# Attention scores from two fp32r parts on 64-row tiles in place of three bf16 parts on 72 rows

## The edit

q and k are split into two fp32r parts (a 12-bit part and the rest) in place of three bf16 parts. That gives four products of parts, or 32 rows for the matmuls of the maxima; with one cleared row (so that the extra row of ones counts for nothing there) they use 33, and 35 with the two rows of the maximum. Two heads lie side by side, on partitions 0 to 63 and 64 to 127, and each matmul reads one half. Successive maxima fills alternate between the halves, and the two matmuls of a score pair use one half each. The permuted copies of the weights, the third part (GpSimd) and a ScalarE pass are gone. Parts are stored with more and smaller transfers (25 per batch in place of 7), and a group is loaded with 8 in place of 9. The maximum's chain has three operations in place of five. The v matmuls, the exponentials and the reductions keep their counts and shapes.

```diff
 QH = N // 2
 QT = QH // P
 UNITS = GROUPS * 2
-PARTS = 3
+PARTS = 2
 PROD = PARTS * PARTS * D
-ROWS = PROD + PARTS
+SROWS = PROD + 1
+ROWS = SROWS + PARTS
+HALF = P // 2
+PAIRS = HG // 2
 VW = D + 1
 HID = 512
 HC = HID // P
 STAGES = int(math.log2(HID))
 EPS = 1e-5
-ONES_BF16 = float(np.array([0x3F803F80], np.uint32).view(np.float32)[0])
 ROT = (0, 1, 7)
-MW = 96
+MCOLS = HG * QT * PARTS
 LEAD = 12
 STEPS = KT
 TB = 512
...
                          w_con, b_con, down_b, out):
-    q_dram = nc.dram_tensor("q_parts", (GROUPS, PARTS, D * HG, N), BF16, kind="Internal").ap()
-    k_dram = nc.dram_tensor("k_parts", (GROUPS, PARTS, D * HG, N), BF16, kind="Internal").ap()
+    q_dram = nc.dram_tensor("q_parts", (GROUPS, PARTS, 2 * D, 2, PAIRS, QH), FP32, kind="Internal").ap()
+    k_dram = nc.dram_tensor("k_parts", (GROUPS, PARTS, 2 * D, PAIRS, N), FP32, kind="Internal").ap()
     v_dram = nc.dram_tensor("v_ones", (GROUPS, P, KT * HG * VW), FP32, kind="Internal").ap()
     o_dram = nc.dram_tensor("o_sums", (GROUPS, 2, HG * VW, QH), FP32, kind="Internal").ap()
...
         rstd = sb("rstd", [P, 2, KT])
-        qx = sb("qx", [P, 2, 2, HG, QH], BF16)
-        kx = sb("kx", [P, 2, HG, N], BF16)
+        qx = sb("qx", [P, 2, 2, PAIRS, QH], FP32R)
+        kx = sb("kx", [P, 2, PAIRS, N], FP32R)
         vg = sb("vg", [P, 2, KT, HG, VW])
         pr = sb("pr", [P, 4, 2, QH])
         mx = sb("mx", [P, 2, HG * QT, 2])
         negm = sb("negm", [P, HG * QT])
-        mres = sb("mres", [P, HG * QT])
-        mparts = sb("mparts", [P, MW], BF16)
-        mrow = sb("mrow", [PARTS * HG * QT, P], BF16)
+        mparts = sb("mparts", [P, MCOLS], FP32R)
+        mrow = sb("mrow", [MCOLS, P])
         xn = sb("xn", [P, KT, E])
         xt = sb("xt", [P, 2, N])
         qkf = sb("qkf", [P, 2, N])
-        qkr = sb("qkr", [P, 2, N])
-        osb = qkr[:, :, :].rearrange("p w (c t) -> p (w c) t", t=QH)
-        qkp = sb("qkp", [P, 2, PARTS, 2, N], BF16)
+        osb = sb("osb", [P, 4, QH])
+        qkp = sb("qkp", [P, 2, PARTS, 2, N], FP32R)
         vst = sb("vst", [P, 2, NG, KT, HG, VW])
...
         block = ctx.enter_context(nc.Block())
         N_ATTN_W, N_FFN_W = 3, 6
-        STORES = 2 * PARTS + 1
-        KQ = 16 * 3 * PARTS
-        MROW = 16
+        STORES = 3 * PARTS * NG + 1
+        KQ = 16 * 2 * 2 * PARTS
+        MROW = 16 * 2
         OST = 16 * HG
-        CH = 5
+        CH = 3
         STEP_IT = 4 * STEPS
         TURNS = UNITS * STEPS // STEP_IT
         TURN_FILLS = 4 * (4 * STEPS + 1)
...
             def load_group(slot, group):
-                for j in range(PARTS):
-                    r = j * PARTS * D
-                    for half in range(2):
-                        sp.dma_start(qx[r:r + PARTS * D, slot, half, :, :],
-                                     q_dram[bass.ds(group, 1), :, :, half * QH:(half + 1) * QH]
-                                     .rearrange("o i (e h) t -> (o i e) h t", h=HG)).then_inc(kq_loaded[slot], 16)
-                    sp.dma_start(kx[r:r + PARTS * D, slot].rearrange("r h t -> r (h t)"),
-                                 k_dram[bass.ds(group, 1), j].rearrange("o (e h) t -> o e (h t)", h=HG)
-                                 .to_broadcast([PARTS, D, HG * N])).then_inc(kq_loaded[slot], 16)
+                for side in range(2):
+                    for a in range(PARTS):
+                        r = side * HALF + a * PARTS * D
+                        e = slice(side * D, (side + 1) * D)
+                        sp.dma_start(qx[r:r + PARTS * D, slot].rearrange("r f j t -> r (f j t)").bitcast(FP32),
+                                     q_dram[bass.ds(group, 1), a, e].rearrange("o e f j t -> o e (f j t)")
+                                     .to_broadcast([PARTS, D, PAIRS * N])).then_inc(kq_loaded[slot], 16)
+                        sp.dma_start(kx[r:r + PARTS * D, slot].rearrange("r j t -> r (j t)").bitcast(FP32),
+                                     k_dram[bass.ds(group, 1), :, e].rearrange("o i e j t -> (o i) e (j t)")
+                                     ).then_inc(kq_loaded[slot], 16)
             def load_v(slot, group):
                 sp.dma_start(vg[:, slot].rearrange("p t h c -> p (t h c)"),
...
                 sp.wait_ge(max_read, turn * TURN_FILLS + fill_of_m(du, last) + 1)
                 slot, half = (du // 2) % 2, du % 2
-                sp.dma_start(qx[PROD:ROWS, slot, half, :, :].rearrange("i h t -> i (h t)"),
-                             mrow[:, :]).then_inc(m_rows_loaded, 16)
+                for side in range(2):
+                    r = side * HALF
+                    sp.dma_start(qx[r + SROWS:r + ROWS, slot, half].rearrange("i j t -> i (j t)").bitcast(FP32),
+                                 mrow[side * MCOLS // 2:(side + 1) * MCOLS // 2, :]
+                                 ).then_inc(m_rows_loaded, 16)
             def store_o(turn, du):
...
             def store_parts(b):
                 s = b % 2
-                for i, ready in enumerate((part1_ready, part2_ready, part3_ready)):
-                    for w, dst in ((0, q_dram), (1, k_dram)):
-                        sp.wait_ge(ready, 2 * b + w + 1)
-                        sp.dma_start(dst[b * NG:(b + 1) * NG, i, :, :], qkp[:, s, i, w, :]
+                for i, ready in enumerate((part1_ready, part2_ready)):
+                    sp.wait_ge(ready, 2 * b + 1)
+                    for g in range(NG):
+                        for half in range(2):
+                            sp.dma_start(q_dram[b * NG + g, i, :, half].rearrange("r j t -> j r t"),
+                                         qkp[g * HG * D:(g + 1) * HG * D, s, i, 0, half * QH:(half + 1) * QH]
+                                         .bitcast(FP32)).then_inc(parts_stored[s], 16)
+                    sp.wait_ge(ready, 2 * b + 2)
+                    for g in range(NG):
+                        sp.dma_start(k_dram[b * NG + g, i].rearrange("r j t -> j r t"),
+                                     qkp[g * HG * D:(g + 1) * HG * D, s, i, 1, :].bitcast(FP32)
                                      ).then_inc(parts_stored[s], 16)
                     if i == 0:
                         sp.wait_ge(v_copied, b + 1)
...
             store_parts(0)
             store_parts(1)
-            sp.wait_ge(ones_cleared, 2)
+            sp.wait_ge(ones_cleared, 4)
             sp.wait_ge(parts_stored[0], 16 * STORES)
             load_group(0, 0)
             load_v(0, 0)
...
             pool.wait_ge(vones_ready, 1)
             batch_rstd(1)
             pool.wait_ge(rstd_ready, 2)
-            for slot in range(2):
-
-                nc.gpsimd.memset(kx[64:96, slot, :, :].rearrange("p h t -> p (h t)").bitcast(FP32), ONES_BF16
-                                 ).then_inc(ones_cleared, 1)
-                pool.wait_ge(ones_cleared, slot + 1)
-                batch_rstd(2 + slot)
-                pool.wait_ge(rstd_ready, 3 + slot)
-
-            for b in range(B):
-
-                for w in range(2):
-                    pool.wait_ge(part2_ready, 2 * b + w + 1)
-                    if b > 0 or w > 0:
-                        pool.wait_ge(part3_ready, 2 * b + w)
-                    nc.gpsimd.tensor_tensor(qkp[:, b % 2, 2, w, :], qkr[:, w, :], qkp[:, b % 2, 1, w, :],
-                                            ALU.subtract).then_inc(part3_ready, 1)
-
+            for side in range(2):
+                r = side * HALF + PROD
+                nc.gpsimd.memset(kx[r:r + ROWS - PROD, :, :, :].rearrange("p s j t -> p (s j t)").bitcast(FP32),
+                                 1.0).then_inc(ones_cleared, 1)
+                nc.gpsimd.memset(qx[r:r + 1, :, :, :, :].rearrange("p s f j t -> p (s f j t)").bitcast(FP32),
+                                 0.0).then_inc(ones_cleared, 1)
+                pool.wait_ge(ones_cleared, 2 * side + 2)
+                batch_rstd(2 + side)
+                pool.wait_ge(rstd_ready, 3 + side)
             steps = [0]
...
                 if b > 1:
                     act.wait_ge(parts_stored[b % 2], 16 * STORES * (b // 2))
                 nc.scalar.copy(qkp[:, b % 2, 0, w, :], qkf[:, w, :]).then_inc(part1_ready, 1)
-
-            def part2(b, w):
-                act.wait_ge(res1_ready, 2 * b + w + 1)
-                nc.scalar.copy(qkp[:, b % 2, 1, w, :], qkr[:, w, :]).then_inc(part2_ready, 1)
             copy_xt(0)
             act.wait_ge(setup_copied, 1)
...
             def residual(b, w):
                 dve.wait_ge(part1_ready, 2 * b + w + 1)
-                if b > 0:
-
-                    dve.wait_ge(part2_ready, 2 * b + w - 1)
-                    dve.wait_ge(part3_ready, 2 * b + w - 1)
-                nc.vector.tensor_tensor(qkr[:, w, :], qkf[:, w, :], qkp[:, b % 2, 0, w, :],
-                                        ALU.subtract).then_inc(res1_ready, 1)
+                nc.vector.tensor_tensor(qkp[:, b % 2, 1, w, :], qkf[:, w, :],
+                                        qkp[:, b % 2, 0, w, :].bitcast(FP32),
```

(70 more changed lines are left out.)

## The computation

```python
qkv = layernorm(x) @ W_qkv + b_qkv
q, k, v = split(qkv, 3)                          # each (4, 1024, 16, 8)
energy = einsum('bqhe,bkhe->bqhk', q, k)         # (4, 1024, 16, 1024)
attn = softmax(energy, axis=-1) / sqrt(128)
a = einsum('bihv,bvhd->bihd', attn, v).reshape(4, 1024, 128) @ W_out + b_out
x1 = x + layernorm(a)
h = layernorm(x1) @ W_exp + b_exp
h = gelu(butterfly(h, up_weights) + up_bias)     # 9 stages over 512 features
y = butterfly(h, down_weights) @ W_con + b_con + down_bias
out = x1 + layernorm(y)
```

## Where the time went without the edit

| | before |
|---|---|
| median of 3 runs | 1035.68 us |
| span of the profiled execution | 1038.5 us |
| TensorE busy, whole span | 909.4 us (88%) |
| VectorE busy | 773.2 us (74%) |
| ScalarE busy | 595.8 us (57%) |
| TensorE busy, 240 to 500 us | 247.01 of 260 us, granted clock 0.97 |
| VectorE busy, 240 to 500 us | 215.80 of 260 us |
| setup, 60 to 120 us | TensorE busy 28.24 of 60 us, granted clock 0.52 |

### Its profile

The page is one execution under the profiler, slowest core; times in us unless marked ns, Lnnn a source line. Parts: engine busy times, 40 slices in busy tenths (PEclk is TensorE's granted clock), DMA queues, the critical chain, the costliest instruction groups (busy, mean ns, idle before and its releaser), DMA issues.

```text
span 1038.5 us, 16682 instructions
## 1 busy us (share of the span) xinstructions
PE 909.4 (88%) x4804; PEld 301.8 (29%) x4804; DVE 773.2 (74%) x1646; ACT 595.8 (57%) x689; POOL 211.9 (20%) x217
## 2 busy tenths in 40 slices
PE   4628279879999999999899989898989999999996
PEld 2411022212222222222222222222222222234874
DVE  6629357858788888787878878787878787866673
ACT  2530045537566666566656666666656565677674
POOL 3637999930000000000000000000000000002564
PEclk9865578879999999998989998989999999999998
DMA  4334421410101101010101010101010102000111
GB/s 123 117 126 158 150 69 65 132 46 22 37 26 35 38 19 52 6 54 3 54 3 54 3 54 3 54 3 54 3 54 3 54 3 66 16 5 30 53 34 42
DMA packets 36913, 50.02 MB, mean 48 GB/s; under 512 B 5139, under 2 KB 27924, under 8 KB 35734
## 3 DMA queue, kind: packets, MB, share of 16 engines
q1 hardware_dynamic: 33330, 39.60, 12.6%
q0 software_dynamic: 2592, 9.44, 2.7%
q10 hardware_dynamic: 964, 0.66, 0.3%
HBM read 36.18 MB, written 13.11 MB: 47 GB/s over the span
## 4 chain that ended last, share of the span: by engine, by line
PE 58%; DMA 17%; SPq 12%; DVE 5%; issue 3%; POOL 2%; ACT 2%; POOLq 0%; DVEq 0%; ACTq 0%
PE ps L997 18%; PE ps L969 18%; PE ps L983 16%; DMA kx<-k_parts 12%; SPq L264 7%; DMA k_parts<-qkp 4%; SPq L335 2%; SPq L267 2%; DVE mx L761 2%; PE ps L1118 2%; PE ps L1112 2%; DMA qx<-mrow 1%; PE ps L1072 1%; POOL qkp L424 1%; POOL rstd L401 0%
## 5 line engine op out<-in xcount | busy, mean ns | idle before, releaser
L761 DVE TENSOR_REDUCE mx<-ps 128x1 f32<-128x512 f32 x1024 | 650.1, 684 | 182.1 <-PE ps L969 180.6
L596 ACT ACTIVATE pr<-ps 128x1024 f32<-128x1024 f32 x512 | 498.4, 1022 | 356.2 <-PE ps L983 356.2
L969 PE MATMUL ps<-kx,qx 72*128 72x512 bf16 x1024 | 375.2, 409 | 66.2 <-DMA kx<-k_parts 58.2
L983 PE MATMUL ps<-qx,kx 75*128 75x512 bf16 x1024 | 316.9, 393 | 24.9 <-DMA qx<-mrow 24.2
L997 PE MATMUL ps<-pr,vg 128*9 128x512 f32 x2048 | 284.8, 630 | 0.0
L969 PEld LDWEIGHTS ps<-kx,qx 72*128 72x128 bf16 x1024 | 82.0, 99 | 397.2 <-DVE mx L761 249.7
L483 POOL TENSOR_TENSOR ve<-mv,eps_c 128x8 f32<-128x8 f32 (+1 forms) x17 | 3.5, 206 | 735.2 <-DVE mv L833 728.9
L983 PEld LDWEIGHTS ps<-qx,kx 75*128 75x128 bf16 x1024 | 99.9, 101 | 145.9 <-DMA qx<-mrow 25.0
L997 PEld LDWEIGHTS ps<-pr,vg 128*9 128x9 f32 x2048 | 30.5, 88 | 110.2 <-issue 98.6
L1118 PE MATMUL ps<-wdn,qkf 128*128 128x128 f32 x256 | 32.6, 278 | 0.8 <-ACT qkf L618 0.8
L1118 PEld LDWEIGHTS ps<-wdn,qkf 128*128 128x128 f32 x256 | 30.1, 192 | 2.5 <-ACT qkf L618 2.0
(11 more groups left out here) (100 smaller groups left out, 410.2 us busy)
## 6 DMA issues: line engine op xcount, KB each, us to landing
qx<-q_parts SPq DMA_DIRECT2D x96, 96.0 KB
kx<-k_parts SPq DMA_DIRECT2D x48, 192.0 KB
wst<-L_ffn_up_weights POOLq DMA_DIRECT2D x9, 512.0 KB, 7.1
wst<-L_ffn_down_weights POOLq DMA_DIRECT2D x9, 512.0 KB, 4.1
q_parts<-qkp SPq DMA_DIRECT2D x12, 256.0 KB
k_parts<-qkp SPq DMA_DIRECT2D x12, 256.0 KB
v_ones<-vst SPq DMA_DIRECT2D x4, 576.0 KB
vg<-v_ones SPq DMA_DIRECT2D x16, 144.0 KB, 6.4
```

The costliest lines, as they stand in the source:

```text
L596: nc.scalar.activation(pr[:, n % 4, :, :], ps[:, 2 + 2 * j:4 + 2 * j, :], ACT.Exp).then_inc(exp_done, 1)
L761: nc.vector.tensor_reduce(mx[:, u % 2, col, k % 2:k % 2 + 1], ps[:, ROT[n % 3], :], AX.X, ALU.max).then_inc(max_read, 1)
L969: nc.tensor.matmul(ps[:, ROT[n % 3], :], qx[0:PROD, slot, qhalf, h, qt * P:(qt + 1) * P], kx[0:PROD, slot, h, half * 512:(half + 1) * 512] ...
L983: last = nc.tensor.matmul(ps[:, 2 + 2 * j + h, :], kx[0:ROWS, slot, 2 * j + h, kt * P:(kt + 1) * P], qx[0:ROWS, slot, half, 2 * j + h, :], ...
```

## On the chip

Slower: a run takes 39.8% more time than it did.

The changed kernel takes 1447.2 us (1444.13 to 1452.05, 4 runs) against 1036.3 us for the kernel before (1032.1 to 1041.29, 4 runs). The ratio is 1.398, 95% interval 1.3915 to 1.4044. It is slower by 40%, where the forecast said 7% faster.

The account below looks back on a forecast made before the run. VectorE was to bound the loop at 2.65 us per step in place of TensorE's 2.82; groups fall from 51 to about 46.5 us, 68 us over 15 groups, setup counted at zero: 967 us, range 925 to 1015.

Parts of the forecast that it names:

- strongest case against itself: Loop and setup: 64-row tiles don't stream together or wait for fp32 weight loads, extra stores cost time: 1045 us; slower: 0.06.
- The 2.82 us of a step: Regular attention-loop step of the kernel before, paced by TensorE: about 1 us weigh-V matmuls, 1.8 us eight score matmuls.
- the 2.48 us of VectorE's reductions: Attention-loop step: VectorE reduces four banks in 2.48 us, then idles 0.33 us; expected to set the end after the change.
- the short one behind a late load: Attention loop: a slower clock follows each late group load; loads lie 51 us apart against 45.1 us for sixteen steps.
- its 2.65: Regular loop step after the change, set by VectorE: 2.48 us, about 0.1 us for chain and row copy, some coupling.
- The setup was taken to cost nothing: Setup: third part and one ScalarE pass saved, more transfers and a third more bytes stored; counted at zero, within 10 us.
- The gain of two tiles side by side: Score part of a step: 0.65 us off, less some 0.2 us for staggered weight loads; TensorE about 2.4 us.
- five slots for matmuls in place of eight: Score part of a loop step: both pairs and the last two maxima fills become one slot each, 0.65 us off.
- allowance for coupling: Loop step: some coupling between the engines, unsized, included in the 2.65 us with VectorE's 2.48 and about 0.1 us.
- 4 us of 6 per group: Group loads in the loop: 8 transfers, not 9, and longer rows, but less slack; 4 us of late-load loss kept.

## Looking back

### Why the prediction was wrong

The forecast was 967 us, with 925 to 1015 as its range. As its strongest case against itself it named tiles that don't run side by side, so that the steps stay as long as before, and a dearer setup: 1045 us. The measured time is 1447.2 us.

**The main cause is TensorE's clock.** In the loop the changed kernel is granted half speed (0.50, 1.2 GHz) from 260 to over 1300 us, although TensorE is busy in 385.9 of the 400 us from 500 to 900. Its score matmuls use 33 or 35 rows of the array each, where the kernel before used 72 and 75. When neutral rows of zeros and ones were added to bring them to 62 and 64, with nothing else changed, the clock in that stretch went to 0.90 and the time fell from 1447.2 to 1206.8 us. When the kernel before was cut to 33 and 35 rows, in bf16 and with the rest as it was, its clock went to 0.50 and it took 1572.8 us in place of 1034.5. The Trainium skill, in TensorE: Matmul & The Clock Gate, section Part 1: The HAM clock gate, lets the clock follow how busy TensorE has been; taken as busy time in the records, that does not hold here, since the cut kernel was busy in all of 400 us at half clock. Whether the chip counts rows, cells or something that goes with them was not tried. The step of the forecast that failed is this one: it took full clock for granted in the steps. The 2.82 us of a step and the 2.48 us of VectorE's reductions came from the kernel before at full clock, the only slower clock that it reckoned with was the short one behind a late load, and none of its cases had the loop at half clock. A step measured 4.12 us in place of its 2.65.

**The setup was taken to cost nothing, within 10 us, and cost 124.8 us.** The forecast counted bytes (a third more) and transfers (25 per batch in place of 7) and not their shape. Each part store had a dimension of two outermost, and by its DMA share it ran on two of the 16 DMA engines: the share was 0.13 and the rate 51 GB/s while nothing else ran. When the transfers were spread (16 rows outermost in the stores of parts and 8 in the loads, with more transfers than in the change), the share was 0.72 and the rate 120 GB/s while only such stores ran, the loop started at 133.4 us in place of 260.1, and the time was 1282.3 us. The Trainium skill, in DMA: Bandwidth & Descriptors, section Why a DMA increments its semaphore by 16 and not by 1, says that the number of engines of a transfer is the largest up to 16 that divides the outermost dimension of both sides; the shares agree (2/16 is 0.125).

**The gain of two tiles side by side was right.** The forecast had five slots for matmuls in place of eight, VectorE setting the pace, and a step of 2.65 us. With 62 and 64 rows the step measured 2.68 us, against 2.82 before. At half clock the same shows without any padding: 4.12 us with the tiles side by side against 5.34 us in the kernel before cut to 33 and 35 rows, so 1.22 us less, and three matmuls of 0.43 us would be 1.29. The fp32 weight loads take 0.19 us each and are not wholly hidden, it seems: the first reduction of a step starts 0.53 us behind the start of its fill, where it started 0.43 us behind before. What bounds the step is less simple than VectorE's 2.48 us: VectorE still idles 0.20 us a step. The chain goes v matmuls 0.98, two maxima fills 0.48, one reduction 0.69, one more fill 0.50, because a fill waits for one of three banks to be reduced. The forecast's allowance for coupling covered this, without naming the chain.

**The wait for the next group's load was under-sized.** The forecast kept 4 us of 6 per group, for fewer transfers and longer rows. With the transfers spread and neutral rows added, a load took 18.9 us against the 10.7 us of four steps, and a group lost 8.6 us (51.5 against 42.9): a wait of 5.8 us and then matmuls at half clock. That is 4.6 us more than forecast, and over 15 groups 69 us, which covers the gap of 65 between 967 and the 1032.0 us that this kernel takes. With half of each load left out the wait was gone and the time 928.7 us. With the neutral rows alone, so with the transfers as the change made them (22.4 us a load), a group lost 12.6 us (55.5 against 42.9). Fewer transfers did not make the load shorter: counting all that is moved meanwhile, the kernel before moves 1.39 MB in the 16.2 us of a load (502.35 to 518.52, 86 GB/s), the changed one 1.26 MB in 22.4 us (56 GB/s).

Put together, of 404 us between the profiled executions 125 lie ahead of the loop and 280 in it. The neutral rows alone gave back 240 us, the spread transfers alone 165, both 415. Even then the change is worth 0.4%, because its loads are longer than those of the kernel before and its shorter steps leave less time to hide them.

### What to carry to other kernels

Before a matmul is narrowed to fewer rows, ask what the clock will do: a trace taken at full clock could not price this kernel, which keeps less of the array at work, and padding with neutral rows is a cheap test. For each new transfer look at the outermost dimension of both sides and at the DMA share of a stretch in which only it runs; a share near 2/16 gives it away. And where a load is hidden behind a fixed number of steps, compare its time with that number of the new, shorter steps before counting their gain.

### What the runs showed that was not expected

- TensorE's clock with the same number and length of bf16 matmuls: 0.94 to 0.97 in the loop with 72 and 75 rows, 0.50 with 33 and 35. Rows that hold only 0 on one side and 1 on the other raised it as well.
- In the changed kernel the clock stayed low even after the last maxima fill, and rose when matmuls of 128 rows by 128 columns joined the loop. From its timeline:

```profile
1328.23 1.89 PE L974 MATMUL ps<-pr,vg 128*9 128x512 f32 x8
...
1331.53 1.89 PE L974 MATMUL ps<-pr,vg 128*9 128x512 f32 x8
1333.35 1.11 PE L1017 MATMUL ps<-ident,dn_y 128*128 128x128 f32 x4
...
1336.16 1.05 PE L974 MATMUL ps<-pr,vg 128*9 128x512 f32 x8
```

The v matmuls, always the same, go from 1.89 to 1.05 us across these.

- Spreading helped the stores of parts more than the loads. The stores went from 51 GB/s at a share of 0.13 to 120 at 0.72. The loads went from 55 GB/s at a share of 0.15 to 67 GB/s at 0.51: over three times the share, and a load took 18.9 us in place of 22.4. What holds the loads back was not tried.
